# A four-layer conv and attention block on one core: the dt stage on packed rows, and the spectrum's product and sum in one VectorE instruction

### What does this kernel compute?

```python
# layer 1, selective scan: the step sizes, and what is scanned
x_dbl = einsum('bkdl,kcd->bkcl', xs, x_proj_w)      # 4 directions, 192 channels, L = 3136
dt_raw, Bs, Cs = split(x_dbl, [6, 22], axis=2)      # 6 + 16 + 16 rows
dts = softplus(einsum('bkrl,kdr->bkdl', dt_raw, dt_proj_w) + dt_proj_b)
# scanned afterwards: exp(dts * A), dts * x, B, C
# layers 2 and 3, Fourier attention
X = fft(h, axis=1, norm='ortho')
xr = relu(X.real * rd - X.imag * idg + rb)
xi = relu(X.imag * rd + X.real * idg + ib)
y = ifft(xr + 1j * xi, axis=1, norm='ortho').real
```

### Which lines change?

In the dt phase the bias comes in as an extra row (row 38 is set to 1 when the projection leaves PSUM, and the second matmul's weights carry the bias there), so |x| and max(x,0) become one instruction each over all 1344 elements. ScalarE writes max(x,0) straight into the dt ring and adds the 1 to e; VectorE subtracts the correction and adds ln in place. The split of B is taken out of the steps: B and C rows are stored in f32, and once per image 64 rows of B per half are loaded back on 128 partitions x 1568 and split there in four passes. The dt, u and B/C rows are stored in pairs of steps. GpSimd has no work left in this phase. In the spectrum phase VectorE computes xi * w + t1 in one instruction for the sum and one for the difference, straight from PSUM, eight in a group of frequencies; GpSimd has no work left there either. The scan phase reads C from the common B/C tensor.

```diff
@@ dt_phase
...
 
-            def store(b, s):
-                for m in range(M):
-                    q = b * M + m
-                    kk, c = divmod(m, NCH)
-                    t = slice(c * CH, (c + 1) * CH)
-                    r = place(s, m, R)
-                    sp.wait_ge(raw_ready, after(q))
+            def store_raw(b, s, i, m):
+                if not completes(m):
+                    return
+                r, (t, part) = place(m, RR)[0], span(m)
+                sp.wait_ge(raw_ready, after(b * M + m))
+                for d in range(2):
+                    sp.dma_start(bc_dram[b, d, m // NCH, :, t], raw[64 * d:64 * d + 2 * NS, r, part]).then_inc(raw_stored[r], 16)
+
+            def store(b, s, i, m):
+                if not completes(m):
+                    return
+                kk, (t, part) = m // NCH, span(m)
+                for ready, buf, r, dram, done in ((dt_ready, dt, place(m, DR)[0], dt_dram, dt_stored), (u_ready, u, place(m, UR)[0], u_dram, u_stored)):
+                    sp.wait_ge(ready, after(b * M + m))
+                    sp.dma_start(dram[b, 2 * kk, :, :, t].rearrange("d p l -> p d l"), buf[:, r, 0:2, part]).then_inc(done[r], 16)
                     for d in range(2):
-                        sp.dma_start(c_dram[b, d, kk, :, t], raw[64 * d + NS:64 * d + 2 * NS, r]).then_inc(c_stored[r], 16)
-                    sp.wait_ge(lo_ready, after(q))
-                    for d in range(2):
-                        dst = b_dram[b, d].rearrange("(f kk n) l -> n f kk l", f=3, kk=2)[:, :, kk, t]
-                        sp.dma_start(dst, bc[64 * d:64 * d + NS, r]).then_inc(b_stored[r], 16)
-                    for ready, buf, r, dram, done in ((dt_ready, dt, r, dt_dram, dt_stored), (u_ready, u, place(s, m, 2), u_dram, u_stored)):
-                        sp.wait_ge(ready, after(q))
-                        sp.dma_start(dram[b, 2 * kk, :, :, t].rearrange("d p l -> p d l"), buf[:, r, 0:2]).then_inc(done[r], 16)
-                        for d in range(2):
-                            sp.dma_start(dram[b, 1, d, 64 * kk:64 * kk + 64, t], buf[64 * d:64 * d + 64, r, 2]).then_inc(done[r], 16)
-            loads_one_ahead(sp, B, load, store)
-            for r in range(R):
-                sp.wait_ge(b_stored[r], 32 * (B * M // R + 1))
-                sp.wait_ge(c_stored[r], 32 * (B * M // R + 1))
-                sp.wait_ge(dt_stored[r], 48 * (B * M // R + 1))
-            for r in range(2):
-                sp.wait_ge(u_stored[r], 48 * (B * M // 2 + 1))
+                        sp.dma_start(dram[b, 1, d, 64 * kk:64 * kk + 64, t], buf[64 * d:64 * d + 64, r, 2, part]).then_inc(done[r], 16)
+
+            def store_pieces(b, s, i, m):
+                if m > 0:
+                    return
+                sp.wait_ge(lo_ready, after(b))
+                for d in range(2):
+                    for f in range(3):
+                        sp.dma_start(b_dram[b, d, 32 * f:32 * f + 32].rearrange("r (g l) -> (r g) l", g=2), pieces[64 * d:64 * d + 64, f]).then_inc(b_stored, 16)
+            pipeline(sp, B, [(0, load), (9, store_raw), (13, store), (28, store_pieces)], M)
+            for r in range(RR):
+                sp.wait_ge(raw_stored[r], 64 * B + 32)
+            for r in range(DR):
+                sp.wait_ge(dt_stored[r], 48 * (4 // DR * 2 * B + 1))
+            for r in range(UR):
+                sp.wait_ge(u_stored[r], 48 * (4 // UR * 2 * B + 1))
+            sp.wait_ge(b_stored, 96 * B + 96)
 
 
             def dt_proj(b, s, i, m):
                 q = b * M + m
+                r, half = place(m, RR)
                 pe.wait_ge(raw_ready, after(q))
                 pe.wait_ge(pos_ready, room(q, 2))
                 for t in range(3):
-                    mm = pe.matmul(psT[:, m % 2, t, 0:CH], wdt[:, m // NCH, t], raw[:, place(s, m, R)], start=True, stop=True)
+                    mm = pe.matmul(psT[:, m % 2, t, 0:CH], wdt[:, m // NCH, t], raw[:, r, half], start=True, stop=True)
                 mm.then_inc(t_psum, 1)
             pipeline(pe, B, [(0, x_proj), (1, dt_proj)], M)
 
...
             act.activation(al[:], al[:], ACT.Exp).then_inc(a_done, 1)
+            act.wait_ge(ones_ready, 1)
 
             def project(b, s, i, m):
                 q = b * M + m
-                r = place(s, m, R)
+                r, half = place(m, RR)
                 act.wait_ge(x_psum, after(q))
-                act.wait_ge(t_psum, room(q, R))
-                act.wait_ge(rest_ready, room(q, R))
-                act.wait_ge(c_stored[r], 32 * earlier(i, s, m, R) + 32)
-                act.activation(raw[:, r], psX[:, m % 2, 0:CH], ACT.Copy).then_inc(raw_ready, 1)
-
-            def high(b, s, i, m):
-                act.wait_ge(raw_ready, after(b * M + m))
-                act.wait_ge(b_stored[place(s, m, R)], 32 * earlier(i, s, m, R) + 32)
-                act.activation(bc[:, place(s, m, R), 0], raw[:, place(s, m, R)], ACT.Copy).then_inc(hi_ready, 1)
-
-            def parts(b, s, i, m):
+                act.wait_ge(t_psum, room(q, 2 * RR - 1))
+                if m % NCH % 2 == 0:
+                    act.wait_ge(raw_stored[r], 32 * stores_before(b, m, RR) + 32)
+                act.activation(raw[:, r, half], psX[:, m % 2, 0:CH], ACT.Identity, bias=one_row[:]).then_inc(raw_ready, 1)
+
+            def magnitude(b, s, i, m):
                 q = b * M + m
-                bias = lambda t: bdt[:, m // NCH * 3 + t:m // NCH * 3 + t + 1]
                 act.wait_ge(t_psum, after(q))
+                act.wait_ge(log1p_ready, room(q, 2))
+                act.activation(e[:, m % 2], psT[:, m % 2, :, 0:CH], ACT.Abs).then_inc(abs_ready, 1)
+
+            def positive(b, s, i, m):
+                q = b * M + m
+                r, half = place(m, DR)
+                act.wait_ge(u_ready, room(q, 2 * DR - 1))
+                if m % NCH % 2 == 0:
+                    act.wait_ge(dt_stored[r], 48 * stores_before(b, m, DR) + 48)
+                act.activation(dt[:, r, :, half], psT[:, m % 2, :, 0:CH], ACT.Relu).then_inc(pos_ready, 1)
+
+            def exponential(b, s, i, m):
+                act.wait_ge(abs_ready, after(b * M + m))
+                act.activation(e[:, m % 2], e[:, m % 2], ACT.Exp, scale=-1.0).then_inc(exp_ready, 1)
+
+            def plus_one(b, s, i, m):
+                q = b * M + m
+                act.wait_ge(exp_ready, after(q))
                 act.wait_ge(lost_ready, room(q, 2))
-                for t in range(3):
-                    a = act.activation(e[:, m % 2, t], psT[:, m % 2, t, 0:CH], ACT.Abs, bias=bias(t))
-                a.then_inc(abs_ready, 1)
-                act.wait_ge(dt_ready, room(q, R))
-                for t in range(3):
-                    a = act.activation(pos[:, place(s, m, R), t], psT[:, m % 2, t, 0:CH], ACT.Relu, bias=bias(t))
-                a.then_inc(pos_ready, 1)
-                act.wait_ge(abs_ready, after(q))
-                act.activation(e[:, m % 2], e[:, m % 2], ACT.Exp, scale=-1.0).then_inc(exp_ready, 1)
+                act.wait_ge(ln_ready, room(q, 2))
+                act.activation(w1[:, m % 2], e[:, m % 2], ACT.Identity, bias=one[:]).then_inc(w1_ready, 1)
 
             def log(b, s, i, m):
                 q = b * M + m
                 act.wait_ge(w1_ready, after(q))
-                act.wait_ge(dt_ready, room(q, R))
-                act.activation(ln[:, place(s, m, R)], w1[:, m % 2], ACT.Ln).then_inc(ln_ready, 1)
-            pipeline(act, B, [(0, project), (1, parts), (0, high), (2, log)], M)
+                act.wait_ge(dt_ready, room(q, 2))
+                act.activation(ln[:, m % 2], w1[:, m % 2], ACT.Ln).then_inc(ln_ready, 1)
+
+            def load_packed(b, s, i, m):
+                if m > 0:
+                    return
+                for r in range(RR):
+                    act.wait_ge(raw_stored[r], 64 * b + 96)
+                act.wait_ge(lo_ready, room(b, 1))
+                for d in range(2):
+                    for kk in range(2):
+                        q = 64 * d + 32 * kk
+                        act.dma_start(packed[q:q + 32], bc_dram[b, d, kk, 0:NS].rearrange("n (g l) -> (n g) l", g=2)).then_inc(packed_loaded, 16)
+
+            def high(b, s, i, m):
+                if m > 0:
+                    return
+                act.wait_ge(packed_loaded, 64 * b + 64)
+                act.wait_ge(b_stored, 96 * b + 96)
+                act.activation(pieces[:, 0], packed[:], ACT.Copy).then_inc(hi_ready, 1)
+
+            def middle(b, s, i, m):
+                if m > 0:
+                    return
+                act.wait_ge(rest_ready, after(b))
+                act.activation(pieces[:, 1], packed[:], ACT.Copy).then_inc(mid_ready, 1)
+            pipeline(act, B, [(2, log), (1, magnitude), (1, positive), (0, project), (1, exponential), (16, load_packed), (18, high), (20, middle), (1, plus_one)], M)
 
...
-            def split(b, s, i, m):
-                q = b * M + m
-                r = place(s, m, R)
```

(178 more changed lines are left out.)

23 lines of the change are left out of this document (9 added, 14 removed).

### What does the profiler show before the change?

How to read it: one execution, slowest core, us unless ns; L and a number is a source line. 1 busy time by engine, 2 the same in 40 slices (tenths; PEclk the granted TensorE clock), 3 DMA queues, 4 the chain that set the end, 5 groups by cost and what they waited for, 6 DMA issues and landing times. The chain is left out here.

```text
span 29092.3 us, 294366 instructions
## 1 busy us (share of the span) xinstructions
PE 21390.3 (74%) x72027; PEld 10831.9 (37%) x72027; DVE 23430.2 (81%) x21722; ACT 12870.6 (44%) x17367; POOL 17329.9 (60%) x9508
## 2 busy tenths in 40 slices
PE   6888897444577777777777777777777098778778
PEld 2333343111233333333333333333333033574575
DVE  7778503887899999999999999999999452576486
ACT  2222413555444444444444444444444065346346
POOL 1222002444699999999999999999999030033033
PEclk9999998777899999999999999999999599878878
DMA  1000544444788888888888888888888962325335
GB/s 38 14 14 14 110 107 114 137 137 136 176 198 200 196 198 199 196 197 199 196 197 199 197 197 199 196 198 200 198 196 194 227 172 72 91 65 86 93 67 85
DMA packets 2335760, 4295.22 MB, mean 148 GB/s; under 512 B 900535, under 2 KB 1347800, under 8 KB 2288763
## 3 DMA queue, kind: packets, MB, share of 16 engines
q1 hardware_dynamic: 2301530, 4149.25, 63.7%
q10 hardware_dynamic: 33024, 134.89, 1.4%
HBM read 3494.71 MB, written 788.91 MB: 147 GB/s over the span
## 5 line engine op out<-in xcount | busy, mean ns | idle before, releaser
L1454 POOL TENSOR_TENSOR scan_c_then_hc<-scan_h,scan_c_then_hc 128x784 f32<-128x784 f32 x6144 | 11216.6, 1850 | 622.3 <-DVE scan_h L1423 615.7
L1311 PE MATMUL scan_psY<-scan_c_then_hc,scan_ident 128*128 128x512 f32 (+1 forms) x24576 | 9001.9, 499 | 11.0 <-ACT scan_y L1368 9.6
L1423 DVE TENSOR_TENSOR_SCAN scan_h<-scan_da,scan_h,scan_psB 128x784 f32<-128x784 f32 x3456 | 6241.1, 1834 | 0.0
L1358 ACT ACTIVATE scan_da<-scan_dt,scan_at 128x784 f32<-128x784 f32 x4608 | 4352.0, 944 | 3847.2 <-DVE scan_h L1423 3847.2
L1311 PEld LDWEIGHTS scan_psY<-scan_c_then_hc,scan_ident 128*128 128x128 f32 x24576 | 4401.9, 193 | 3724.2 <-issue 3046.6
L1298 PE MATMUL scan_psB<-scan_brow,scan_sel 96*128 96x512 bf16 (+1 forms) x12288 | 2899.6, 338 | 3786.4 <-DVE scan_h L1423 3566.4
L1404 DVE TENSOR_TENSOR scan_psB<-scan_u,scan_psB 128x784 f32<-128x784 f32 x4608 | 4296.7, 962 | 296.8 <-PE scan_psB L1298 246.8
L1446 POOL TENSOR_TENSOR scan_b_then_db<-scan_u,scan_b_then_db 128x784 f32<-128x784 f32 x1536 | 2845.1, 1852 | 445.6 <-ACT scan_b_then_db L1346 445.2
L1298 PEld LDWEIGHTS scan_psB<-scan_brow,scan_sel 96*128 96x128 bf16 x12288 | 845.4, 98 | 5812.7 <-DVE scan_h L1423 5320.4
L2102 POOL TENSOR_TENSOR spectrum_both<-spectrum_t 96x896 f32<-96x896 f32 (+2 forms) x256 | 674.9, 2636 | 3272.3 <-DVE spectrum_t L2120 3272.3
L1346 ACT ACTIVATE scan_b_then_db<-scan_psB 128x784 f32<-128x784 f32 x1536 | 1266.2, 824 | 2732.7 <-PE scan_psB L1298 2456.8
(11 more groups left out here) (245 smaller groups left out, 28525.8 us busy)
## 6 DMA issues: line engine op xcount, KB each, us to landing
scan_c_then_hc<-c_rows SPq DMA_DIRECT2D x3072, 784.0 KB, 9.1
scan_dt<-dt SPq DMA_DIRECT2D x384, 392.0 KB
scan_u<-u SPq DMA_DIRECT2D x384, 392.0 KB
dt<-dt_dt SPq DMA_DIRECT2D x224, 448.0 KB, 2.7
u<-dt_u SPq DMA_DIRECT2D x224, 448.0 KB, 2.7
spectrum_y<-first_step SPq DMA_DIRECT2D x64, 1218.0 KB
y<-scan_y ACTq DMA_DIRECT2D x192, 392.0 KB, 8.6
scan_brow<-b_rows SPq DMA_DIRECT2D x384, 147.0 KB
```

The lines of the kernel that those rows point to most:

```text
L1311: mm = pe.matmul(psY[:, lo:hi], ident[:], hc[:, i % CR, lo:hi], start=n == 0 and d == 0, stop=n == NS - 1)
L1358: act.activation(out, dt[d][:, t0:t0 + SC], ACT.Exp, bias=0.0, scale=at[d][:, n:n + 1]).then_inc(da_ready, 1)
L1423: dve.tensor_tensor_scan(h[:, n, way], decay[:, way], db[:, way], 0.0 if c == 0 else h[:, n, last:last + 1], ALU.mult, ALU.add).then_inc(h ...
L1454: pool.tensor_tensor(c, h[:, n], c, ALU.mult).then_inc(hc_ready, 1)
```

### How fast was the old version?

| what | value |
| --- | --- |
| time, median of 3 | 29082.47 us (29074.43 to 29094.88) |
| the profiled execution's own time | 29094.04 us |
| its span in the trace | 29092.3 us |
| mean granted clock of TensorE | 0.909 of full speed |
| busy: PE, DVE, ACT, POOL | 74%, 81%, 44%, 60% of the span |
| PE MATMUL of dt_psT, first and last start | 4772.4 and 7566.1 us |
| DVE multiplications into dt_u, last start | 7602.0 us |
| PE MATMUL of spectrum_psX (two phases), first and last start | 25291.8 and 28399.3 us |
| HBM read and written | 3494.71 MB and 788.91 MB |

### What happened to the run time?

Run time went down by 4.7%.

The kernel after takes 27728.1 us (27684.37 to 27747.23) where the kernel before took 29088.68 in the same comparison: ratio 0.9529, 95% interval 0.9513 to 0.9546, 1361 us less. The prediction was 27822 us, range 27600 to 28150.

What follows compares the result with a forecast made beforehand. The prediction took VectorE, stretched by GpSimd, to bound the dt phase, and ScalarE after the change. From 29082 us it took 980 for the dt phase and 280 for both spectrum phases: 27822 us, range 27600 to 28150.

Steps and rivals of the forecast that it cites:

- GpSimd stretches VectorE: dt phase and spectrum: VectorE instructions beside GpSimd's addition take longer, the combine 2416 instead of 610 ns.
- In the dt phase VectorE is the limit: dt phase before the change: VectorE busy 2261 of 2798 us, 12.5 us for each of 224 steps.
- mostly go: dt phase: ScalarE's 1328 us of waits for stores should mostly go, as rows are stored earlier and in pairs.
- ScalarE becomes the limit, at 8.1 us a step: dt phase after the change: ScalarE bounds the step at 8.1 us, 1815 for the phase, 980 saved.
- half a microsecond a step: dt phase: 8.1 us taken over ScalarE's 7.4 plus 0.2, for some waits once per image and DMA at about 0.7.
- Three products of u at a third of 1.56 us: dt phase: VectorE's three products each cost a third of a 1.56 us pass, within 6.2 us a step.
- Spectrum, 140 us in each phase: Spectrum: about 135 us less for VectorE, 140 taken as saved in each phase, 280 for both.
- TensorE, feared as the next limit: Spectrum phases: TensorE, busy 666 us at clock 0.74, comes close to being the limit.
- The scan is untouched: Scan phase: no change in time, so no term in the sum.
- The strongest way to the other side: Two-pair rings and B's round trip hold ScalarE at 12.8 us a step, small passes eat spectrum's gain: 29150 us; slower 0.03.

### Why was the prediction right, and which steps of it missed?

**The main cause.** In the dt phase GpSimd no longer runs beside VectorE, the stores no longer hold up the projection, and VectorE has fewer passes: 2802 us became 1825. With GpSimd's passes moved to VectorE and nothing else changed, the phase took 2223 us; with only the B and C stores issued three steps ahead of the dt and u stores, 2336; with both, 2036. The last 212 us came with the rest of the change, and at least 113 of them needed less work on VectorE (e + 1, and the splitting of B in every step): with both edits it was still busy for 1938 us. In the spectrum, 901.6 and 894.5 us became 744.3 and 711.1. GpSimd's sum moved to VectorE brought 50 and 43 of that, and the fused passes, the only difference left in these phases, the other 248 of 341 us.

**GpSimd stretches VectorE: right.** Two combine instructions of one shape took 2416 ns beside GpSimd's addition and 610 without it. With one pass of 1344 elements given back to GpSimd in the new kernel, the sum of VectorE's groups fell by 18 us instead of 349, and the whole got 126 us slower. The plainest case is a pair of products of u in that run: the first, begun before GpSimd's pass, took 0.61 us, and the second 3.46 us, ending 0.48 us after GpSimd did. The Trainium skill, page "SBUF — State Buffer", section "SBUF: two separate sides", says that the two engines share a port pair that one of them holds for a whole instruction while the other blocks. With these 3.46 us the trace agrees. The section "Who interferes with whom" of the same page of the Trainium skill counts casts among the instructions that can collide with GpSimd. Here too the trace agrees: the cast to bf16 took 1804 ns in the mean in the kernel before and 389 with GpSimd idle.

**What the stretching is worth: not all of the 579 us.** Moving GpSimd's passes took 330 us off VectorE's busy time in the dt phase and 249 off its idle time. The passes themselves are faster on VectorE (1554 and 621 ns instead of 3321 and 2927), which shortens the chain of a step as well; no run separates that from the stretching.

**"In the dt phase VectorE is the limit": only half right.** It was busy for 81% of the phase, and the other fifth was not slack. Every store went through one queue in the order of the steps. The C store of step m stood behind the u store of step m - 1, and ScalarE could not project step m + 4 before it had landed; that is the 1328 us of ScalarE's waiting, which the prediction took for something that would "mostly go" without saying that it held the phase. Issued ahead, the same stores made the phase 466 us shorter. It was a second limit of nearly the same size, and the two overlapped by 280 us (579 + 466 - 766). The forecast did not suffer, because it added up the new step from ScalarE's work and not from what each old limit had cost.

**ScalarE becomes the limit, at 8.1 us a step: right in size, 1825 us over 224 steps, but the waits came from elsewhere.** ScalarE's work came out as added up, five passes of 1284 to 1416 ns and one copy of 637. On top of it the prediction had put half a microsecond a step, down to some waits once per image. The one such wait that it names, the round trip of B through HBM, cost ScalarE 5 us in the whole phase. The idle time came through the u ring of two pairs: u stores stood behind waits for later projections and for B's parts in SyncE's queue, and VectorE waited 227 us for them. With the stores moved up one place and B's parts down three, the phase took 1667 us, 7.4 us a step, with ScalarE busy for 94% of a stretch in its middle. That the half microsecond fitted is luck: it had been put down for other waits.

**Three products of u at a third of 1.56 us: a term too small.** They take 0.81 us each, not 0.52 (0.6 us in the seven steps of an image that read x in row order, 1.0 in the seven that read it by columns), so VectorE has 7.1 us a step and not 6.2, and is hardly less busy than ScalarE (1534 and 1586 of 1844 us). It did not show in the sum, as ScalarE's step was the longer one.

**Spectrum, 140 us in each phase, 157 and 183 measured: the size near, the account incomplete.** The prediction took the phase to shrink as VectorE's busy time does. That fell from 703 to 533 us, 170 instead of 135; the stretched groups of smaller shape had been left out. But the two do not move together: GpSimd's sum moved to VectorE took 98 us off its busy time and 50 off the first phase, the fused passes another 73 and 107. TensorE, feared as the next limit at 666 us busy, fell to 590 and 558 with the same matmuls, as its granted clock rose from 0.73 and 0.75 to 0.81 and 0.86. The phase's length goes with that clock even where its code is the same: in the kernel after and two variants that differ from it in the dt phase alone, the six spectrum phases took 706 to 744 us at clocks of 0.87 to 0.81, with VectorE busy for 532 to 533 us in each. The difference between 157 and 183 lies within this scatter, so that 140 came near is in part luck.

**"The scan is untouched": a term at nothing that brought 34 us.** Its instructions are the same, but it reads C from the tensor shared with B, and took 14903 instead of 14937 us. Why stays open. Between the profiled executions 1366 us went and not the 1260 forecast; the difference is these 34 us, the spectrum's 61 over its forecast and 15 elsewhere, less 3 in the dt phase.

**The strongest way to the other side** (buffer rings of two pairs and the round trip of B, holding ScalarE's step at 12.8 us) did not come about: the step took 8.1 us. A milder form of its first half did, the 227 us of waiting for u stores.

### What carries over to other kernels?

Before giving GpSimd an elementwise pass to relieve a busy VectorE, look for instructions of one shape with two durations: where they exist, the pass may save VectorE next to nothing: here one of 349 us took 18 us off it. When an in-order queue carries stores that free different buffers, a buffer's store may stand behind the end of another step's chain; read the engine's wait for that store as part of a loop before calling it slack, and try the order of the issues first. Two causes found this way need not add.

### What did the runs show of the hardware that was not expected?

- TensorE's granted clock in the first spectrum phase was 0.73 in the kernel before, 0.76 with GpSimd's sum moved to VectorE and 0.81 in the kernel after, with the same matmuls in 901, 852 and 745 us. The phase length also goes with the clock where the code is the same: with one pass of the dt phase given back to GpSimd, and with the dt and u stores issued one step earlier, the two spectrum phases showed (PEclk is the granted clock; a block for each kernel):

```profile
core 0: us, PE busy (x) PEld busy (x) DVE busy (x) ACT busy (x) POOL busy (x), PEclk, DMA share, GB/s
24356.00:25095.00 739.00, 586.12 (x4642) 570.18 (x4642) 532.42 (x1423) 375.90 (x771) 0.00 (x0) 0.82 0.39 81
26465.00:27208.00 743.00, 588.19 (x4640) 572.97 (x4640) 532.29 (x1423) 376.41 (x771) 0.00 (x0) 0.81 0.39 80
```

```profile
24133.00:24859.00 726.00, 573.41 (x4640) 556.38 (x4640) 532.52 (x1423) 376.52 (x771) 0.00 (x0) 0.83 0.40 82
26228.00:26934.00 706.00, 548.91 (x4643) 531.40 (x4643) 532.15 (x1423) 377.23 (x771) 0.00 (x0) 0.87 0.41 84
```

  VectorE and ScalarE are busy for the same time to 1 or 2 us; TensorE's busy time and the phase fall together as the clock rises. Which of the two drives the other no run shows.
- The scan phase, with the same arithmetic in all kernels, took 14931 to 14951 us in the four profiled kernels that store C and B as before, and 14903 to 14906 in the four that read C from the tensor shared with B. What of the layout does it was not tried.
- A product of 128 x 448 took 0.62 us with x read in row order and 1.01 to 1.02 with x read by columns, 56 elements apart, the other operand and the output being the same. The timeline of the kernel after, a step of each kind:

```profile
4840.02 0.62 DVE L1153 TENSOR_TENSOR dt_u<-dt_dt,dt_x 128x448 f32<-128x448 f32 x1
...
4868.18 1.02 DVE L1153 TENSOR_TENSOR dt_u<-dt_dt,dt_x 128x448 f32<-128x448 f32 x1
```

- In the dt phase, the same 16 DMA engines moved 136 GB/s at a share of 0.48 in the kernel before, and up to 249 at 0.87 in the kernel after with the dt and u stores issued one step earlier. By these figures a full share would move 283 and 286 GB/s (an estimate), so the transfers did not get cheaper with stores in pairs; the engines were only kept busier.
